# Moving the first loads, the last column's products and some waits in a feature-transformer kernel

### What is the reference?

```python
def crelu(x):
    return jnp.clip(x, 0.0, 1.0)
wp = wfts @ ft_w.T + ft_b          # wfts, bfts (1024, 5120); ft_w (257, 5120)
bp = bfts @ ft_w.T + ft_b
w, wpsqt = (wp[:, :256], wp[:, 256:])
b, bpsqt = (bp[:, :256], bp[:, 256:])
acc = stm * jnp.concatenate([w, b], axis=1) + (1.0 - stm) * jnp.concatenate([b, w], axis=1)
x = crelu(acc)
x = crelu(x @ l1_w.T + l1_b)       # 512 -> 32
x = crelu(x @ l2_w.T + l2_b)       # 32 -> 32
x = x @ l3_w.T + l3_b              # 32 -> 1
return x + (wpsqt + bpsqt) * (stm - 0.5)
```

### What does the change do?

Some weights and samples change their place in memory: the tiles of a chunk of four lie in reverse order (`tile_place`), chunks swap the two halves of the weight ring (`w_place`), so that the first two weight tiles and the first sample tile lie side by side and are loaded as one slab, 64 partitions on SyncE's queue and 64 on ScalarE's. There are 15 warm-up matmuls in place of 8. Slots 0 to 4 are loaded and cast tile by tile, in place of 0 to 3. The psq products on TensorE are those of slots 0 to 3 and 12, 13, in place of 4 to 7 and 12, 13. After slot 20 the low bits of a pair are read ahead of the odd slot's cast; slot 24 is cast by ScalarE; up to slot 38 VectorE casts ahead of its psq sum. Layers 2 and 3 of phase 0 and the output move to later slots. In the last layers the biases of phase 0 are added on VectorE and ScalarE, and phase 1's output takes four rows, with one layer-3 matmul in place of four.

```diff
-WARM = 8
-FIRST = 4
+WARM = 15
+FIRST = 5
+FIRST_TILES = (slice(KC - 1, KC), slice(KC - KS, KC - 1), slice(0, KC - KS))
-ACT_CAST = {s for s in range(FIRST, SLOTS) if s % 2 == 1}
-PE_PAIRS = {7: (4,), 9: (6,), 15: (12,)}
+ACT_CAST = {s for s in range(FIRST, SLOTS) if s % 2 == 1} | {24}
+PE_PAIRS = {4: (0, 2), 15: (12,)}
-DVE_HIDDEN = (29, 31)
-PSQ_FIRST = 26
-PE_LAYERS = (25, 27, 29)
-ACT_OUTPUT = 33
+DVE_HIDDEN = (29, 33)
+PSQ_FIRST = 38
+PE_LAYERS = (25, 29, 33)
+ACT_OUTPUT = 37
...
+        W_END = W_RING * KC * HALF
+        w_raw = raw[:, 0:W_END].rearrange("p (j k n) -> p j k n", k=KC, n=HALF)
+        x_raw = raw[:, W_END:].rearrange("p (j k n) -> p j k n", k=KS, n=WIDE)
+        def w_place(c):
+            return (c + 1) % W_RING
+        def tile_place(k):
+            return k // KC * KC + KC - 1 - k % KC
...
+        def load_slab(eng, half):
+            rows = slice(half * P // 2, (half + 1) * P // 2)
+            eng.dma_start(raw[rows, W_END - KS * HALF:W_END + WIDE], slab[rows, :]).then_inc(slab_landed, 16)
...
-            sp.dma_start(w_raw[:, 0, 0:KS], w[0][:, 0:KS]).then_inc(w_first_landed[0], 16)
+            load_slab(sp, 0)
             load_first(1)
-            sp.dma_start(w_raw[:, 0, KS:KC], w[0][:, KS:KC]).then_inc(w_first_landed[1], 16)
+            sp.dma_start(w_raw[:, w_place(0), 0:KC - KS], w[0][:, 0:KC - KS]).then_inc(w_first_landed, 16)
...
             load_first(6)
             load_first(7)
+            load_weights(2)
+            load_first(8)
+            load_first(9)
...
-            act.dma_start(x_raw[:, 0, 0], x[0][:, 0]).then_inc(x_first_landed[0], 16)
-            for part, tiles in enumerate((slice(0, 1), slice(1, KS), slice(KS, KC))):
-                act.wait_ge(w_first_landed[tiles.start // KS], 16)
-                nc.scalar.copy(w_hi[:, tiles], w_raw[:, 0, tiles]).then_inc(hi_first_ready, 1)
+            load_slab(act, 1)
+            act.wait_ge(slab_landed, 2 * 16)
+            for part, tiles in enumerate(FIRST_TILES):
+                if part == 2:
+                    act.wait_ge(w_first_landed, 16)
+                nc.scalar.copy(w_hi[:, tiles], w_raw[:, w_place(0), tiles]).then_inc(hi_first_ready, 1)
...
-                if s % 2 == 1 and s == SLOTS - 1:
+                if s % 2 == 1 and s > PER:
                     check_low_bits(s // 2)
                 if s in ACT_CAST:
                     cast_slot(s)
...
-                if s % 2 == 1 and s < SLOTS - 1:
+                if s % 2 == 1 and s < PER:
                     check_low_bits(s // 2)
...
             for t in range(KS, FIRST * KS):
-                if t == 2 * KS:
-                    lo_part(1)
-                dve.wait_ge(x_first_landed[t], 16)
+                if t == 2 * KS or t == 4 * KS:
+                    lo_part(t // KC)
+                wait_tile(dve, t)
                 cast_first(t, slice(0, WIDE))
+                if t == 3 * KS:
+                    set_up_psq()
+            wait_landed(dve, FIRST - 1)
+            add_psq(FIRST - 1)
...
-                if s < 2 * FIRST:
-                    wait_landed(dve, s - FIRST)
-                    add_psq(s - FIRST)
-                elif s not in PE_PSQ:
+                if s not in PE_PSQ:
                     wait_landed(dve, s)
                     add_psq(s)
...
             pe.wait_ge(psq_ready[run], 1)
-            nc.tensor.matmul(Y_BANK, con[0:1, C_B3:C_B3 + P], ones[0:1, :], start=True, stop=False,
-                             skip_group_check=True)
             for q in range(QUARTERS):
-                nc.tensor.matmul(Y_BANK[quarter(q), :], pick[:, :], psq[:, q * P:(q + 1) * P],
-                                 start=False, stop=False, skip_group_check=True)
+                samples = psq[:, q * P:(q + 1) * P]
+                if run == 1:
+                    nc.tensor.matmul(Y_ROWS, pick[:, HID + QUARTERS - 1 - q:HID + 2 * QUARTERS - 1 - q], samples,
+                                     start=(q == 0), stop=False, skip_group_check=True)
...
+            if run == 1:
+                done = nc.tensor.matmul(Y_ROWS, con[:, C_W3_ROWS:C_W3_ROWS + QUARTERS], hidden2[:, :],
+                                        start=False, stop=True, skip_group_check=True)
...
             pe.wait_ge(y_ready[0], 1)
-            pe_l1_bias(pe)
+            pe_biases(pe)
             for m in range(MT):
                 pe.wait_ge(hidden0_ready[1], m + 1)
-                pe_l1(pe, m, 0, 1)
+                pe_l1(pe, m, 0, 1, False)
             pe_psq(pe, 1)
-            pe_l2_bias(pe)
```

More of the change, by code:

```diff
@@ L83 @@
 C_W3 = C_B2 + P
-C_B3 = C_W3 + HID
-C_BP = C_B3 + P
+C_W3_ROWS = C_W3 + HID
+C_B = C_W3_ROWS + QUARTERS
+C_BP = C_B + 3
 C_WP = C_BP + 1
@@ L111, with build @@
 PAIRS = pairs_until(SLOTS)
-def build(nc, x, w, consts, stm, out):
+def build(nc, slab, x, w, consts, stm, out):
     with ExitStack() as ctx:
@@ L137, in build @@
         ones = sb("ones", [P, P], F32)
-        pick = sb("pick", [P, HID], F32)
+        pick = sb("pick", [P, HID + 2 * QUARTERS - 1], F32)
         side = sb("side", [P, BATCH], F32)
@@ L158, in build @@
         Y_BANK = bank[:, 1, 0:P]
+        Y_ROWS = bank[0:QUARTERS, 1, 0:P]
         FLAG_AT = bank[0:1, 3, 0:1]
@@ L164, in build @@
         side_landed = sem("side_landed")
-        x_first_landed = [sem(f"x_first_landed{i}") for i in range(FIRST * KS)]
-        w_first_landed = [sem(f"w_first_landed{i}") for i in range(2)]
+        slab_landed = sem("slab_landed")
+        x_first_landed = [sem(f"x_first_landed{i}") for i in range(1, FIRST * KS)]
+        w_first_landed = sem("w_first_landed")
         x_landed = [sem(f"x_landed{j}") for j in range(RING)]
@@ L191, in build @@
         black_ready = [sem(f"black_ready{r}") for r in range(RUNS)]
+        hidden_step = [sem(f"hidden_step{r}") for r in range(RUNS)]
         mix_step = [sem(f"mix_step{r}") for r in range(RUNS)]
@@ L209, in build, with wait_tile @@
         g_cast_zeroed = sem("g_cast_zeroed")
+        def wait_tile(eng, t):
+            if t == 0:
+                eng.wait_ge(slab_landed, 2 * 16)
+            else:
+                eng.wait_ge(x_first_landed[t - 1], 16)
         def wait_landed(eng, s):
             if s < FIRST:
-                for landed in x_first_landed[KS * s:KS * (s + 1)]:
-                    eng.wait_ge(landed, 16)
+                for t in range(KS * s, KS * (s + 1)):
+                    wait_tile(eng, t)
             else:
@@ L280, in dve_hidden1 @@
             dve.wait_ge(l1_done[run], 1)
-            nc.vector.tensor_scalar(hidden1[:, :], L1_BANK, 0.0, 1.0, ALU.max, ALU.min).then_inc(hidden1_ready[run], 1)
+            if run == 1:
+                nc.vector.tensor_scalar(hidden1[:, :], L1_BANK, 0.0, 1.0, ALU.max, ALU.min).then_inc(hidden1_ready[run], 1)
+            else:
+                nc.vector.tensor_scalar(hidden1[:, :], L1_BANK, con[:, C_B:C_B + 1], 0.0,
+                                        ALU.add, ALU.max).then_inc(hidden_step[run], 1)
+                dve.wait_ge(hidden_step[run], 1)
+                nc.vector.tensor_scalar(hidden1[:, :], hidden1[:, :], 1.0, None, ALU.min).then_inc(hidden1_ready[run], 1)
@@ L283, in dve_hidden2 @@
         def dve_hidden2(dve, run):
             dve.wait_ge(l2_done[run], 1)
-            nc.vector.tensor_scalar(hidden2[:, :], L2_BANK, 0.0, 1.0, ALU.max, ALU.min).then_inc(hidden2_ready[run], 1)
+            if run == 1:
+                nc.vector.tensor_scalar(hidden2[:, :], L2_BANK, 0.0, 1.0, ALU.max, ALU.min).then_inc(hidden2_ready[run], 1)
+            else:
+                nc.vector.tensor_scalar(hidden2[:, :], L2_BANK, con[:, C_B + 1:C_B + 2], 0.0,
+                                        ALU.add, ALU.max).then_inc(hidden_step[run], 1)
+                dve.wait_ge(hidden_step[run], 2)
+                nc.vector.tensor_scalar(hidden2[:, :], hidden2[:, :], 1.0, None, ALU.min).then_inc(hidden2_ready[run], 1)
@@ L287, in act_output @@
         def act_output(act, unit, run):
             act.wait_ge(y_done[run], 1)
-            nc.scalar.copy(y[:, :], Y_BANK).then_inc(y_ready[run], 1)
-            act.wait_ge(y_ready[run], 1)
             rows = out[unit * UNIT:(unit + 1) * UNIT].rearrange("(q c) a -> q (c a)", q=QUARTERS)
-            act.dma_start(rows, y[0:P:HID, :]).then_inc(out_landed[run], 16)
+            if run == 1:
+                nc.scalar.activation(y[0:QUARTERS, :], Y_ROWS, ACT.Identity,
+                                     bias=con[0:QUARTERS, C_B + 2:C_B + 3]).then_inc(y_ready[run], 1)
+                act.wait_ge(y_ready[run], 1)
+                act.dma_start(rows, y[0:QUARTERS, :]).then_inc(out_landed[run], 16)
+            else:
+                nc.scalar.activation(y[:, :], Y_BANK, ACT.Identity,
+                                     bias=con[:, C_B + 2:C_B + 3]).then_inc(y_ready[run], 1)
+                act.wait_ge(y_ready[run], 1)
+                act.dma_start(rows, y[0:P:HID, :]).then_inc(out_landed[run], 16)
@@ L299, in pe_psq, with pe_biases, pe_l1 @@
```

(101 more changed lines are left out.)

25 lines of the change are left out of this document (11 added, 14 removed).

### Where does the old version spend its time?

One profiled execution on the slowest core, in us unless ns is written; L12 is line 12 of the kernel. 1 busy time (PEld: TensorE's weight loads), 2 busy tenths in 40 slices (PEclk: granted clock), 3 DMA queues, 4 the chain that ended last, 5 costly groups with the idle time before them and its releaser, 6 DMA issues.

```text
span 177.8 us, 2100 instructions
## 1 busy us (share of the span) xinstructions
PE 165.0 (93%) x798; PEld 127.7 (72%) x798; DVE 142.0 (80%) x156; ACT 120.9 (68%) x79; POOL 2.1 (1%) x9
## 2 busy tenths in 40 slices
PE   7599999999999999999999997779999999599992
PEld 2388877676788868887788865558788886487870
DVE  0455897979792999999999999999999988154671
ACT  2355698959599799999999663907596979801110
POOL 4000000000000000000000000000000000000000
PEclk9999999999999999999999999999999999789999
DMA  4999979699999999999995629997294800000000
GB/s 125 394 413 411 427 265 418 216 405 372 423 431 419 411 416 370 431 415 411 420 391 238 236 31 405 337 335 308 50 416 147 338 0 0 2 0 4 4 0 0
DMA packets 8235, 48.18 MB, mean 271 GB/s; under 512 B 920, under 2 KB 928, under 8 KB 3616
## 3 DMA queue, kind: packets, MB, share of 16 engines
q1 hardware_dynamic: 8064, 47.51, 67.5%
q10 hardware_dynamic: 160, 0.53, 1.0%
HBM read 48.03 MB, written 0.00 MB: 270 GB/s over the span
## 4 chain that ended last, share of the span: by engine, by line
PE 27%; DVE 13%; issue 10%; ACT 3%; DVEq 0%; ACTq 0%
PE bank L617 24%; DVE psq_acc L492 5%; ACT low_bits L420 3%; DVE x_cast L480 3%; PE bank L314 1%; DVE diff L251 1%; DVE hidden L253 1%; DVE diff L247 1%; DVE hidden L255 1%; DVE psq_acc L269 1%; PE bank L327 0%; PE bank L334 0%; DVE psq_acc L273 0%; DVE psq_acc L490 0%; DVE hidden L281 0%
## 5 line engine op out<-in xcount | busy, mean ns | idle before, releaser
L617 PE MATMUL bank<-x_cast,w_hi 128*128 128x512 f32 x320 | 103.3, 401 | 3.6 <-DVE x_cast L502 1.9
L617 PE MATMUL bank<-x_cast,w_lo 128*128 128x512 f32 x320 | 101.3, 394 | 0.0
L492 DVE SCALAR_TENSOR_TENSOR psq_acc<-x_raw,con,psq_acc 128x1024 f32<-128x1024 f32 x64 | 78.0, 1277 | 0.0
L617 PEld LDWEIGHTS bank<-x_cast,w_hi 128*128 128x128 f32 x320 | 60.0, 191 | 20.9 <-issue 4.6
L420 ACT ACTIVATE low_bits<-x_raw 128x4096 uint8<-128x4096 uint16 x20 | 72.4, 3621 | 0.4 <-DMA x_raw<-x 0.3
L617 PEld LDWEIGHTS bank<-x_cast,w_lo 128*128 128x128 f32 x320 | 61.2, 191 | 13.2
L427 ACT CAST x_cast<-x_raw 128x2048 fp32r<-128x2048 f32 x18 | 34.5, 1915 | 24.1 <-PE bank L617 17.9
L480 DVE CAST x_cast<-x_raw 128x2048 fp32r<-128x2048 f32 x18 | 22.0, 1222 | 5.2 <-DMA x_raw<-x 3.5
L472 DVE TENSOR_TENSOR w_lo<-w_raw,w_hi 128x1024 fp32r<-128x1024 f32 x9 | 11.0, 1222 | 4.7 <-ACT w_hi L411 4.7
L502 DVE CAST x_cast<-x_raw 128x1024 fp32r<-128x1024 f32 (+1 forms) x9 | 5.6, 633 | 10.3 <-DMA x_raw<-x 10.2
L411 ACT CAST w_hi<-w_raw 128x1024 fp32r<-128x1024 f32 x9 | 9.4, 1048 | 5.3 <-DMA w_raw<-w 5.3
(11 more groups left out here) (44 smaller groups left out, 32.4 us busy)
## 6 DMA issues: line engine op xcount, KB each, us to landing
x_raw<-x SPq DMA_DIRECT2D x36, 1024.0 KB, 6.8
w_raw<-w SPq DMA_DIRECT2D x9, 512.0 KB, 10.3
x_raw<-x SPq DMA_DIRECT2D x7, 512.0 KB, 9.2
x_raw<-x ACTq DMA_DIRECT2D x1, 512.0 KB, 5.4
w_raw<-w SPq DMA_DIRECT2D x2, 256.0 KB, 5.7
side<-stm SPq DMA_DIRECT2D x1, 512.0 KB, 7.4
con<-consts SPq DMA_DIRECT2D x1, 309.5 KB, 9.9
out<-y ACTq DMA_DIRECT2D x2, 2.0 KB
```

Of the source, the lines that this page charges most:

```text
L492: done = nc.vector.scalar_tensor_tensor(acc, x_raw[:, s % RING, kk], weight, acc, ALU.mult, ALU.add)
L617: return nc.tensor.matmul(bank[:, acc_bank(s // PER, m, b), :], (w_hi, w_lo)[part][:, k, m * P:(m + 1) * P], x_cast[:, s % CASTS, kk, b * ...
```

### How fast was the old version?

| what | value |
|---|---|
| median of three runs | 181.5 us |
| the profiled execution's own time | 179.63 us |
| its span in the trace | 177.8 us |
| TensorE matmuls, busy | 165.0 us (93%), 798 |
| VectorE busy | 142.0 us (80%) |
| ScalarE busy | 120.9 us (68%) |
| DMA | 48.18 MB, mean 271 GB/s |

### What was expected?

The prediction took TensorE to bound the kernel, with about 32 us of starts, waits and drains to win from. 1.1 + 3.3 + 4.2 + 0.4 = 9.0 us off 181.5, with 1 us given back, made 173.5 us, range 171 to 178.

### What happened to the run time?

Change in run time: -5.5%.

The changed kernel takes 170.53 us (median of four runs, 170.49 to 171.43). The kernel before took 180.72 us in the runs that go with it (median of four, 179.52 to 181.71); the ratio of the means is 0.945, with a 95% interval of 0.937 to 0.953. The profiled execution took 170.50 us, with a span of 168.7 us, where the one before took 179.63 with 177.8: the two traces differ by 9.1 us.

The account below looks back on a forecast made before the run.

Parts of the forecast that it names:

- Start: First main products and slot 2: fifteen warm-ups bridge the hole, full pace at about 8.3 instead of 10.10; 1.1 us counted.
- These products should go at full pace: First eight main products on TensorE: with fifteen warm-ups they no longer take about 0.45 us each.
- The psq products are as many as before, only earlier.: TensorE's psq products on the first slots: same number, moved earlier, no gain counted.
- Middle: TensorE at 93 to 130 us: later layers and one cast moved to ScalarE remove idle times of 1.1 and 2.2; 3.3 us.
- Flag: Last low-bit checks: made ahead of their casts, pair 19 ends some 3.7 us earlier; 4.2 us gained on TensorE.
- Both go: At the flag: TensorE's 2.5 us wait and the 1.7 us lost to the lower clock after it disappear, 4.2 us.
- End: Last layers: one bias matmul pair and three of four layer-3 products leave TensorE's chain; about 0.4 us.
- The 1 us given back: Last slots: a new wait on their arrival was expected to cost 1 us of the gain.
- The base: Whole kernel before the change: the median of 181.5 us from which the forecast gains were taken off.

### Why the time fell, and why the forecast was wrong

The main cause of the fall, from 180.72 to 170.53 us, is that the low sum, for which TensorE waits ahead of slot 36, comes 7.4 us earlier: at 145.61 us in the trace after, at 152.99 before. VectorE computes it, and four things make up all but 0.2 us of the 7.4. VectorE reaches its cast of slot 20 2.85 us earlier, since the loads no longer have holes around slots 6 to 9. Its waits for TensorE to free the ring of casts, 0.41 and 1.25 us, are gone. So is its wait of 2.13 us for ScalarE's last check. And the cast of slot 24, which took 1.1 us of its queue, is ScalarE's; the biases that VectorE adds now take 0.6 us back. TensorE gets 1.4 us more after the flag, where its clock no longer falls, and 0.3 us in the last layers: 9.1 us, the difference of the two traces.

Three parts of the change carry it. With only the psq products of the first slots put back, the kernel took 174.89 us; with only the small layers put back to their old slots, 175.24 us; with only the low-bit checks put back behind the casts, 173.63 us. Added up that is 12.2 us, more than the whole gain: the parts share the stretch ahead of slot 36, and each of them put back alone also brings back a loss of clock (the windows after the waits show 0.58, 0.54 and 0.50). With 8 warm-ups in place of 15 the time stayed, 170.61 us. What the cast of slot 24 on ScalarE, the slab and the biases bring alone was not run.

The forecast was 173.5 us, 171 to 178. Three of its steps failed: it put the earlier psq products at nothing, it let TensorE's wait ahead of slot 36 go, and it gave 1 us back for a wait that never came.

Point by point, as the forecast put it:

- **Start, 1.1 us.** "These products should go at full pace": they do, 0.23 us apart from 7.08 on. Slot 2 starts 0.6 us earlier and not 1.1, as the first product starts 0.3 us later and the fourth sample tile lands at 12.27 in place of 12.00. But none of it reaches the end. With 8 warm-ups TensorE started slot 4 1.1 us later and the time was the same, since TensorE waits 2.6 us for the low sum ahead of slot 36 anyway: that wait shrank by 1.0 us. The step counted an early gain into the sum without asking where TensorE waits next.
- **"The psq products are as many as before, only earlier."** This step failed most clearly: it put at nothing a change that is worth 4.4 us when it alone is undone. Taken by TensorE at slot 4, slots 0 to 3 are free at once, so the loads of slots 8 and 9 are issued from 24.5 us on; with the products on the old slots they are issued at 32.96 (32.78 before the change), when VectorE has summed the old ones. The loads keep 410 GB/s and more where they fell to 265 and 216 before, and the cast of slot 20 on VectorE comes at 80.56 in place of 83.41. With the products put back it comes at 83.31 and the low sum 2.74 us later; the other 1.7 us of the 4.4 follow TensorE's wait, then 3.00 us, after which the clock is granted at 0.58.
- **Middle, 3.3 us.** The mechanism was right and the size too small. TensorE reaches layer 1 at 100.68 us in place of 103.10 and the end of slot 28 at 116.64 in place of 124.73: its lead grows by 5.7 us, of which 0.6 us is given back by the time it waits for the low sum, as it runs one layer more in between. Both waits are gone, 3.3 us; with the layers of phase 0 put back alone TensorE waits 3.68 us again and the kernel takes 4.7 us more. Layer 1 took 2.61 us and takes 1.23, since the three pairs of bias matmuls, 0.4 us each, are gone from phase 0, too; the forecast counted such a pair only at the end.
- **Flag, 4.2 us.** "Both go" failed: the wait stayed, 2.59 us in place of 2.46. ScalarE ended the last check at 143.22, as early as hoped, but the low sum stands behind the last psq sum in VectorE's queue. With that one instruction moved ahead, the wait was 0.24 us and the time 168.25 us. The checks still matter, since with them put back ScalarE is later than VectorE again, by 1.2 us. The forecast had 2.5 us of the 4.2 from the end of this wait, and none of them came; what came in their place is that the wait begins 7.5 us earlier and the low sum comes 7.4 us earlier. What did go is the slow stretch after the wait: TensorE's lead is 7.4 us at the flag and 8.8 us at the first bias matmul of the last layers, so 1.4 us, where 1.7 was forecast. It went though the wait is as long as it was, so the step was right in this by luck, and why the clock held is not shown.
- **End, 0.4 us.** Near: the last layers take 168.7 - 161.3 = 7.4 us, before 177.8 - 170.1 = 7.7.
- **The 1 us given back** for a wait on the last slots' arrival: it did not come. The loads have ended by 135 us (no bytes from the 33rd of 40 slices on), and from 111 us on no engine waits for a load.
- **The base and the range.** The terms were read from an execution of 179.63 us and taken off a median of 181.5. The executions of the kernel before with a mean granted clock of 0.987 to 0.990 took 179.15 to 180.49 us; those with 0.969 to 0.981 took 180.54 to 181.57, and one 182.78. Three of four of the changed kernel had 0.998 to 1.0 and 170.5 us, the fourth 0.989 and 171.43. So the steadier clock goes with a part of the gain that the traces of one execution each don't show: the medians differ by 10.2 us and the traces by 9.1. Against the forecast the time is 3.0 us too short: 1.0 us was given back to a wait that never came, 1.2 us more was gained than the 9.0 of the sum, and 0.8 us is the base, 180.72 in place of 181.5. Each of the three alone would cover the 0.5 us by which the time left the range. That the sum of 9.0 is so close to the 9.1 of the traces is chance: the start's 1.1 us and the 2.5 us of the flag's wait were not gained, and the ring and the biases of phase 0 were not counted.

**What a wait costs after it.** With the checks put back TensorE waited 3.84 us, the clock was granted at 0.50, the lower of its two levels, 1.2 GHz, over the next 5 us, and products started 0.43 us apart. With 28 matmuls, whose output is not used, put into the same wait it was granted at 1.00 (2.4 GHz) and they started 0.23 us apart; from the low sum to the end it took 22.4 us in place of 25.5. So the slow products follow from TensorE standing still and not from late casts or weights. The 0.54 after the 3.68 us wait is the mean of a window, from 113 to 119.5 us, in which products are 0.43 us apart up to 118.9 and 0.23 us after, so both levels occur in it. The Trainium skill (TensorE: Matmul & The Clock Gate, Part 1: The HAM clock gate) says that the lower clock is the default and activity releases it, with two levels and none between; the 0.50 and 1.00 of these windows, and 0.43 against 0.23 us, agree with the two levels.

### What carries over to other kernels?

- When what an early stage wins is followed by a longer wait for an engine that it does not speed up, it is worth nothing: look first for the last wait, and at what stands ahead of the awaited instruction in the other engine's queue. Here a reduction of 0.17 us stood behind a psq sum of 2.4 us, and with it moved ahead the kernel was 2.3 us faster.
- In a ring of buffers the time at which a slot is given back counts, not only how much work each engine does: as many products as before, of the first four slots in place of the next four, closed two holes in the loads.
- What TensorE waits can cost more after the wait: 1.7 us after one of 3.00 us, 2.5 after 3.68 and 3.1 after 3.84 (against the same wait filled). A wait that can't be taken away can be filled.

### What did the runs show of the hardware that was not expected?

- Whether the clock falls is not fixed by the length of the wait alone: after 2.46 us (the kernel before) it was granted at 0.57 from 153 to 157 us (0.79 from 152 to 160), after 2.59 us (the changed kernel's profile) at 1.00 all along. After 3.00, 3.68 and 3.84 us it was granted at 0.58, 0.54 and 0.50 in the windows behind them. With 8 warm-ups in the changed kernel TensorE waited 2.23 us ahead of its first product; the first four products still started 0.23 us apart, and from 9.5 to 11.3 us the clock was granted at 0.50. What decides between 2.46 and 2.59 us stays open.
- The slab in halves on two queues lands at 6.5 us; the weights alone landed at 5.7 and the sample tile at 6.2 before. The 0.3 us by which the first product is later did not show in the time; the slab was not run alone.
- Fifteen warm-ups took 5.09 us, not fifteen times the 0.45 us of the eight before: their weight loads start 0.43 us apart up to 4.71 us, and from there on six of them take 1.21 us together. In the other runs with fifteen they took 5.36 to 5.97 us. Half the pace at the start shows in no row of the granted clock, which is 1.00 from 0 to 7 us.
